# The order of the scaled sum and the candidate's tanh on ScalarE in a graph layer

**Profiler page.** How to read it: one execution, slowest core, us unless ns; L and a number is a source line. 1 busy time by engine, 2 the same in 40 slices (tenths; PEclk the granted TensorE clock), 3 DMA queues, 4 the chain that set the end, 5 groups by cost and what they waited for, 6 DMA issues and landing times.

```text
span 3430.3 us, 90152 instructions
## 1 busy us (share of the span) xinstructions
PE 3355.9 (98%) x22746; PEld 2992.2 (87%) x22747; DVE 3057.0 (89%) x10198; ACT 2363.8 (69%) x5982; POOL 2678.5 (78%) x3189
## 2 busy tenths in 40 slices
PE   6999999999899999999999999999999999999998
PEld 5888888888688888888888888888888888888887
DVE  6888888888589999999999999999999999999998
ACT  4666666666477777777777777777777777777776
POOL 3666666666578888888888888888888888888886
PEclk9999999999899999999999999999999999999999
DMA  5666666666434444444343444444434444444443
GB/s 173 238 239 237 234 239 240 234 239 242 167 116 123 125 124 124 123 125 126 121 127 122 127 120 127 121 127 121 127 121 127 121 126 125 123 125 124 127 121 88
DMA packets 271310, 517.69 MB, mean 151 GB/s; under 512 B 55334, under 2 KB 157766, under 8 KB 258856
## 3 DMA queue, kind: packets, MB, share of 16 engines
q1 hardware_dynamic: 214984, 414.38, 37.5%
q0 software_dynamic: 56288, 102.89, 9.7%
HBM read 311.44 MB, written 205.62 MB: 151 GB/s over the span
## 4 chain that ended last, share of the span: by engine, by line
PE 71%; DVE 1%; issue 0%; POOL 0%; ACT 0%; DMA 0%; SPq 0%; POOLq 0%; DVEq 0%; ACTq 0%
PE bank L932 47%; PE bank L989 5%; PE bank L981 3%; PE bank L966 3%; PE bank L967 3%; PE bank L976 3%; PE bank L995 3%; PE bank L919 2%; PE bank L998 1%; PE bank L921 1%; POOL sb_msg_l L1297 0%; DMA sb_part<-xa_rows 0%; DVE sb_xn L1155 0%; ACT sb_mh L1025 0%; DVE sb_stats L1160 0%
## 5 line engine op out<-in xcount | busy, mean ns | idle before, releaser
L1278 POOL DMA_INDIRECT sb_got<-xb_rows,sb_slot x782 | 779.4, 997 | 143.5 <-issue 129.2
L630 POOL DMA_INDIRECT edge_table<-sb_pay,sb_index x586 | 574.0, 980 | 196.4 <-issue 186.0
L932 PE MATMUL bank<-sb_whh,sb_xh 128*128 128x512 f32 (+1 forms) x3128 | 711.0, 349 | 0.0
L932 PE MATMUL bank<-sb_wc,sb_mh 128*128 128x512 f32 (+1 forms) x3128 | 682.1, 340 | 0.0
L1297 POOL TENSOR_TENSOR sb_msg_l<-sb_msg,sb_msg_h 128x512 fp32r<-128x512 f32 x391 | 564.1, 1443 | 85.2 <-ACT sb_msg L1041 81.8
L932 PEld LDWEIGHTS bank<-sb_wc,sb_mh 128*128 128x128 f32 x3128 | 507.3, 188 | 89.4
L932 PEld LDWEIGHTS bank<-sb_whh,sb_xh 128*128 128x128 f32 x3128 | 480.1, 190 | 35.7
L1072 ACT ACTIVATE sb_cand<-sb_cand_in 128x256 f32<-128x256 f32 x391 | 163.5, 418 | 399.3 <-DVE sb_cand_in L1143 399.3
L932 PE MATMUL bank<-sb_whh,sb_xl 128*128 128x512 f32 (+1 forms) x1564 | 402.6, 339 | 0.0
L932 PE MATMUL bank<-sb_wc,sb_ml 128*128 128x512 f32 (+1 forms) x1564 | 402.2, 338 | 0.0
L1025 ACT ACTIVATE sb_mh<-bank 128x384 fp32r<-128x384 f32 x391 | 192.2, 492 | 260.9 <-PE bank L989 260.9
(11 more groups left out here) (148 smaller groups left out, 9339.7 us busy)
## 6 DMA issues: line engine op xcount, KB each, us to landing
sb_part<-xa_rows SPq DMA_DIRECT2D x390, 256.0 KB, 3.0
xa_rows<-sb_parts SPq DMA_DIRECT2D x97, 1024.0 KB
sb_xs<-in_x_dram SPq DMA_DIRECT2D x390, 128.0 KB, 2.0
out_dram<-sb_out_sb SPq DMA_DIRECT2D x390, 128.0 KB
sb_x<-in_x_dram SPq DMA_DIRECT2D x97, 512.0 KB
xb_rows<-sb_rows SPq DMA_DIRECT2D x97, 512.0 KB
sb_got<-xb_rows,sb_slot POOLq DMA_INDIRECT x782
edge_table<-sb_pay,sb_index POOLq DMA_INDIRECT x586
```

The source lines that it names most:

```text
L630: pool.indirect_dma_start(table, bass.IndirectOffsetOnAxis(ap=index[:, c % 2, n:n + 1], axis=0), pay[:, c % 2, n:n + 1], None, bounds_chec ...
L932: mm = nc.tensor.matmul(bank, left(k), right[:, k, a:z], start=first and n == 0, stop=last and n == 5, skip_group_check=put)
L1278: pool.indirect_dma_start(got[:, c % 3, r * D:(r + 1) * D], None, xb_rows, bass.IndirectOffsetOnAxis(ap=slot[:, (c // GROUP) % 2, r, c % G ...
```

**Old kernel.**

| what | value |
|---|---|
| median of three runs | 3431.88 us (3431.1 to 3432.66) |
| profiled execution, its own time | 3432.02 us |
| profiled execution, span | 3430.3 us |
| mean granted TensorE clock | 0.995 of full |
| TensorE busy (matmul) | 3355.9 us, 98% |
| VectorE busy | 3057.0 us, 89% |
| GpSimd busy | 2678.5 us, 78% |
| ScalarE busy | 2363.8 us, 69% |

**Reference program.**

```python
h = jnp.concatenate([x[row], x[col]], axis=-1)             # 75000 edges, N = 50000 nodes, D = 256
msgs = jax.nn.silu(h @ W1.T + b1) @ W2.T + b2
agg = jax.ops.segment_sum(msgs, row, num_segments=n_nodes)
agg = agg / (cnt + 1e-08)                                  # cnt: edges of each node
gi = agg @ w_ih.T + b_ih
gh = x @ w_hh.T + b_hh
r = jax.nn.sigmoid(i_r + h_r)
z = jax.nn.sigmoid(i_z + h_z)
n = jnp.tanh(i_n + r * h_n)
x_new = (1.0 - z) * n + z * x
y = gamma * (x_new - mu) / jnp.sqrt(var + 1e-05) + beta
out = layernorm(x + y)
```

**Modification.** In ScalarE's list of stages the scaled sum of the present tile is put ahead of the candidate's tanh of the tile before. No instruction, operand or semaphore changes.

```diff
                     with act.If(rounds["ACT"] <= FAST):
-                        run(act, ((-1, mean_high), (1, x_high), (1, copy_sel_t), (0, silu), (-5, second_norm), (2, widen_sel), (0, put_n), (-1, gates), (-1, candidate), (0, scale_sum)), -2, NT + 5)
+                        run(act, ((-1, mean_high), (1, x_high), (1, copy_sel_t), (0, silu), (-5, second_norm), (2, widen_sel), (0, put_n), (-1, gates), (0, scale_sum), (-1, candidate)), -2, NT + 5)
```

**Effect.** Run time went up by 3.1%.

With the scaled sum ahead of the candidate's tanh the kernel takes 3538.45 us (median of three runs, 3538.11 to 3538.61), against 3431.88 us before: the ratio is 1.031, with a 95% interval of 1.0287 to 1.0334, so 106.6 us slower. The profiled execution has a span of 3536.9 us, with a mean granted clock of 0.996 of full, against 0.995 before. The clock does not explain the loss.

A forecast was written before the change was run, and what follows sets the result against it. The prediction took TensorE to bound the last stage; removing its wait for the scaled sum, 391 tiles times about 0.04 us, or 16 us, gave 3416 us, with a range of 3396 to 3433 us.

The forecast's parts named there:

- TensorE bounds the stage, and waits a little for the scaled sum: Last stage, 391 tiles: TensorE busy 500.00 us in 500; the mean's transposes wait for the scaled sum, 0.03 to 0.1 us a tile.
- The sum of 391 times 0.04 us, 16 us: Forecast gain over the last stage's tiles from removing TensorE's wait at the transposes: about 16 us, giving about 3416 us.
- The estimate ran from 0.03 to 0.1 us: Loss per tile at the transposes of the mean, their weight load not being hidden; 0.1 us a tile would give 39 us.
- The candidate's tanh is late by 0.4 us, with 0.5 us of slack on GpSimd: Tanh ends at about 2557.35 instead of 2556.95 us; GpSimd's difference needs it only at 2557.85, so slack covers the delay.
- the way named for a slower kernel (3451 us): Late candidate's tanh delays GpSimd's gathers and low part of the messages, costing 0.05 us a tile; chance of slower 0.08.
- the gain at the transposes: Scaled sum starts 0.25 us earlier, so TensorE's wait on it at the mean's transposes goes: about 0.04 us a tile.

**Why the prediction was wrong.**

The prediction was 3416 us, with a range of 3396 to 3433 us; the kernel took 3538.45 us against 3431.88 us before.

**The main cause.** Two pairs of instructions of VectorE and GpSimd meet in time once the new order has shifted the engines against each other by tenths of a microsecond, and VectorE's takes about a microsecond more. The first is VectorE's residual (the scaled state added to x and beta), in every third tile: it runs while GpSimd issues a gather and starts its difference of x and the candidate, and takes 1.34 us, where the same place took 0.79 us before. By that VectorE reaches its selection masks (which message belongs to which node) 0.44 us late, just when GpSimd starts the low part of the messages, and they take 1.41 us instead of 0.47; they end 0.22 us after the low part has. That tile lasts 7.35 us for 6.32. With the low part made to wait for the masks the kernel took 3441.45 us, so taking the second collision away gave back 97.0 us, the cost of the added wait included; with the residual moved ahead of the addition of beta instead, where it takes 0.48 us, the kernel took 3391.05 us, another 50.4 us less. And in the kernel before, with ScalarE's order untouched, moving the masks behind the new state made every tile collide and cost 429 us (3860.13 us, one execution).

**TensorE bounds the stage, and waits a little for the scaled sum.** Right. With the residual moved ahead in both, the kernel takes 3435.54 us with ScalarE's old order and 3391.05 us with the new one. In one tile TensorE's weight load for the transposes then comes 0.17 us behind the end of the scaled sum instead of 0.05 us, and in the average tile the whole gain lies at the transposes: 0.065 us from the matmul ahead of them to the first of them (0.176 to 0.111 us) and 0.051 us from there to the next product (0.303 to 0.252 us).

**The sum of 391 times 0.04 us, 16 us.** The mechanism was right and the term too small: 44.5 us, or 0.11 us a tile. The estimate ran from 0.03 to 0.1 us, and the sum took a value near its lower end without a row that spoke for it.

**The candidate's tanh is late by 0.4 us, with 0.5 us of slack on GpSimd.** The slack did cover the delay: GpSimd's difference waited for the candidate 4.8 us in all after the change, 3.1 us before. A candidate that comes too late for GpSimd was also the way named for a slower kernel (3451 us), and it is not the one that came.

**The step that failed.** The sum had one term, the gain at the transposes, and after the slack of the candidate was checked everything else was put at nothing. What the shift does to instructions that VectorE and GpSimd run at the same time had no term and no reason for being left out. Measured, that term is a loss of 147.4 us (3538.45 us against 3391.05 us with the residual moved ahead), against the gain of 44.5 us (moving the residual costs the kernel before 4 us by itself). The trace of before had the distances, though not their price: in one third tile the masks started at 2553.51 us and the low part at 2554.00, so 0.49 us lay between the starts. After the change the masks were 0.44 us later in the tile and the low part 0.06 us earlier, and nothing of the 0.49 us was left. That the residual was already being lengthened could be read too: 754 ns on average on the page of before, for 0.48 us where nothing held it in later runs.

The Trainium skill, "SBUF — State Buffer", section "Who interferes with whom", says that VectorE's second pair of SBUF ports is GpSimd's only one, that a tensor_scalar from SBUF to SBUF can run in a mode that uses it, that an instruction with two SBUF inputs contends with a GpSimd instruction that reads SBUF, and that whichever issues first keeps the pair for its whole instruction while the other blocks. By that rule the masks (one source, fp16, SBUF to SBUF) and the new state (two SBUF inputs) can be held by the low part, and the trace agrees: 1.41 us for 0.47, and 1.42 us for 0.42. For the residual and the difference the recorded starts of the changed kernel do not give that order: the residual started 0.30 us ahead (2600.45 against 2600.75 us) and still lost, 1.34 us for 0.48, while the difference ran in 0.75 us, as it does where nothing lengthens it; the measurement decides.

**What stays open.** What holds the residual is not shown. Its start against that of the difference does not tell. Before the change it started 0.46 us ahead in a third tile (2551.29 against 2551.75 us), took 0.79 us, and the difference took 0.93 us, as if each had waited a little. After it the lead was 0.30 us in one third tile and 0.47 us in the next (2620.27 against 2620.74 us), the residual took 1.34 and 1.51 us, and the difference 0.75 us. In the tile between, with a lead of 0.45 us (2613.82 against 2614.27 us), neither was lengthened: 0.48 and 0.75 us. And with the residual moved ahead in the kernel before, it took 1.09 us although it started 0.77 us ahead of the difference, while GpSimd issued a gather. That issue is a rival to the difference, and no run took it away; but with both swaps the residual took 0.48 us beside such an issue (2605.46 us against 2605.21), so it does not explain everything either. That the register instruction of the wait for the gathered rows makes the third tile special is read from the trace, and was not tried either.

**What to carry to other kernels.**

When engines are shifted against each other, compare the starts of the instructions that VectorE and GpSimd run at nearly the same time, not the semaphores alone. For the masks it was the order of the starts that counted. Masks that started 0.28 us ahead of the low part took 0.39 us though they were still running when it began (2616.29 against 2616.57 us, in a tile of the changed kernel that was not slow), and masks that started 0.01 us behind it took 1.41 us. A gain of 0.1 us a tile can be real and be hidden under a loss of 1 us in every third; look at tiles one by one before the change is thrown away. Here the change together with one more swap on VectorE gave 3391 us, a ratio of 0.9882 to the kernel before, while ScalarE's swap alone was 3.1% slower and VectorE's alone 0.1% slower.

**What the runs showed of the hardware.**

- GpSimd's low part of the messages (128x512, two SBUF operands) takes 1.20 us where VectorE is held by it, and 1.48 us where it starts while VectorE's masks still run and the new state follows them (on average the low part at 2.70 us into the tile, the masks from 2.41 to 2.79, the new state at 2.71, in the first place of a group with the change and the residual moved ahead). In that order the meeting costs 0.28 us, all of it on GpSimd; in the other it costs VectorE 1 us. Masks that started 0.09 us behind the low part (2601.08 against 2600.99 us, in the kernel before with the masks behind the new state) took 1.35 us and ended after it.
- A busy share hides this. VectorE was busy for 465.23 us of 500 after the change and 463.51 us before, while it completed 4.5% fewer instructions (1433 for 1501): the time in which an instruction is held counts as busy.
